# Two gated layers on one Trainium2 core: the down bias as a selector product in the expert loop, and a merge that sums four rows as two wide halves

## The chip, the cores and the metric

One NeuronCore of a Trainium2 chip runs the whole program. The metric is the device time of one execution in microseconds. TensorE is PE in the profile, VectorE DVE, ScalarE ACT, GpSimd POOL, and SyncE, which here issues DMAs only, SP.

## The reference, cut to what matters

```python
x = x + tanh(g_xattn[0]) * L0_xattn(layernorm(x), ...)   # long convolution, 8 x 8 heads
x = x + tanh(g_ffn[0])   * L0_ffn(layernorm(x), ...)     # 2048 tokens, 32 experts, top 4
x = x + tanh(g_xattn[1]) * L1_xattn(layernorm(x), ...)   # attention to ctx_2048 with a mask
x = x + tanh(g_ffn[1])   * L1_ffn(layernorm(x), ...)     # 32 experts, top 8 with a threshold

# L0_ffn, per token and chosen expert e
gate = min(x @ w_gate[e] + b_gate[e], 7);  up = clip(x @ w_up[e] + b_up[e], -7, 7)
out_e = ((up + 1) * gate * sigmoid(1.702 * gate)) @ w_down[e] + b_down[e]
y = sum over the 4 chosen experts of weight_e * out_e
```

The change concerns `b_down` (32 rows of 256) and the sum over the four chosen experts.

## The kernel before, in words

There are 2048 tokens of 256 elements: 16 tiles of 128 rows. The stages follow one another: the convolution (to about 142 us of the span), routing of layer 0 (`prepare(0)`, to 180), its expert loop (`experts(0)`, 183 to 410), the merge with layer 1's attention (410 to 505), routing of layer 1, its expert loop (540 to 756), and the output.

**The first expert loop.** Tokens are gathered by expert into tiles of 128 rows; two tiles make a pair, and one step of the loop (`by_tiles`) works on several pairs at once, each a few steps behind the last. A trip that is not fixed is a hardware loop of two steps; six or fewer steps drain the pipeline. There are 40 pairs here. Every engine has its own `step(v, ...)`, and its order in it is the order of its queue:

- VectorE (L1561): `mark(v)`, `index(v-1)` (where the rows of a pair are), `first_half(v-4)` (clamps of gate and up, L1525 and L1528), `weigh(v-6)` (L1553 to L1559: the down product leaves PSUM, times the routing weight, as two L1557; it then counts `y`), `second_half(v-4)` (L1535, L1538).
- TensorE (L1078): it loads the experts' numbers (L1085), then `find_rows(v-1)` (L1018), `x_turn(v-3)` (L1027), `gate_up(v-4)` (L1050, L1052), `h_turn(v-5)` (L1060), `down(v-6)` (L1074). `gate_up` adds the input biases as a product of a one-hot matrix `sel` (the columns of `eye2` that belong to a tile's expert) with `in_bp`. `down(v)` writes `bank[6 + p]`, p the parity of v, and waits until `y` of the pair two before is counted (L1065).
- ScalarE (L806): `x_turned(v-3)`, `sigmoid(v-4)`, `h_turned(v-5)`, `keep_weights(v-2)`, which also makes `sel` (L781).
- GpSimd (L602): `gather(v-1)` (L582) and `add_rows(v-6)` (L595), two indirect DMAs each. A scatter writes a weighted row to `y_table`, four slots to a token.

Ahead of the loop TensorE waits for `s_bias` at 3 and then runs four warm-up products (`keep_warm(4)`).

**The merge.** When all scatters have landed, SP loads `y_rows` from `y_table` in eight pieces of 1 MB, one per pair of token tiles, and between them the context rows `memory` in two pieces of 1 MB, ahead of pieces 1 and 5 (L365 to L370). TensorE turns the routing weights `cw` (16 products, L1114), ScalarE copies them (L824), and per pair two products `cw^T @ down_b` (L1122) give the weighted down bias. GpSimd writes `home_rows` (L646) and sums the four rows of a token in three adds of 512 elements a partition (L629). VectorE adds the bias from PSUM (L1596) and the sum (L1599), then takes statistics. GpSimd turns them into scales, ScalarE normalises (L835), and the attention of the pair follows: turn_x, scores, mask_scores (L1635 to L1641), exponent (L848), turn_attn (L1149), readout (L1157), the add of the readout (L1621), statistics (`v2`), scales(2), the second normalisation, and the router of layer 1.

## Time and profile before

| what | value |
|---|---|
| runs (3) | 775.7 us median, 775.14 to 776.54 |
| profiled execution | 774.35 us, its span 772.6 us |
| granted TensorE clock, mean over the span | 0.921 of full speed |
| TensorE busy | 608.2 us, 79% |
| VectorE busy | 506.0 us, 65% |
| GpSimd busy | 506.9 us, 66% |
| ScalarE busy | 241.1 us, 31% |

The profile is of one execution. Its times count from the start of the span; the shares are means over stages that differ much, so that each stage has to be read by itself. A matmul's end is modelled, and register loads and waits are not busy time: in the chain of waits they stand as "DVEq" (an engine's queue) and "issue".

### The profile page before, as it was taken

What the parts mean: (1) busy time and instruction counts of PE and PEld (TensorE: products, weight loads), DVE (VectorE), ACT (ScalarE), POOL (GpSimd) and SP (SyncE); (2) the same over time, 40 slices, a digit from 0 to 9 for tenths busy, and PEclk for the clock granted to TensorE, in tenths of its full rate; (3) what the DMA queues carried; (4) which work ended last, traced back from release to release, by engine and by line L of the source; (5) the groups of instructions that cost most, each with busy time, mean ns of one, the idle gap of its engine ahead of it and who ended that gap; (6) DMA issues with size and microseconds to landing.
All of it is one profiled execution on the core that took longest, in us unless ns stands there. A gap on an engine that the chain in (4) does not pass through costs nothing.

```text
span 772.6 us, 13938 instructions
## 1 busy us (share of the span) xinstructions
PE 608.2 (79%) x3096; PEld 465.4 (60%) x3097; DVE 506.0 (65%) x1523; ACT 241.1 (31%) x785; POOL 506.9 (66%) x497
## 2 busy tenths in 40 slices
PE   4989999676877788787774776677999999999920
PEld 1444554643766666666652555534799888888820
DVE  5999998596777877878851566266556555555212
ACT  4441120140533334334321454302343333333200
POOL 5889996043677777777764986102468888888750
PEclk9999999898999999999986599568999999999985
DMA  8990003553232322222327933741244444444448
GB/s 280 398 382 0 1 10 154 152 147 79 76 103 76 96 74 82 82 83 90 96 84 297 401 138 126 243 112 38 63 76 77 79 81 80 72 78 74 74 45 326
DMA packets 49522, 96.98 MB, mean 126 GB/s; under 512 B 16964, under 2 KB 38085, under 8 KB 47184
## 3 DMA queue, kind: packets, MB, share of 16 engines
q1 hardware_dynamic: 30256, 62.35, 23.2%
q0 software_dynamic: 19200, 34.21, 20.1%
q8 instruction: 14, 0.23, 0.1%
q14 instruction: 20, 0.16, 0.1%
q10 hardware_dynamic: 32, 0.02, 0.0%
HBM read 71.65 MB, written 32.01 MB: 134 GB/s over the span
## 4 chain that ended last, share of the span: by engine, by line
DVE 25%; PE 19%; issue 19%; POOL 14%; DMA 13%; DVEq 5%; ACT 3%; SPq 1%; POOLq 0%; ACTq 0%
DMA acc<-X,idx_y 5%; PE bank L1043 4%; DVE scratch L1557 3%; DVEq L302 2%; POOL X L582 2%; DMA X<-table,idx_x 2%; POOL fold L514 2%; PE bank L1069 2%; POOL acc L598 2%; DVE xn L1508 2%; DVE found L1511 2%; POOL X L507 2%; PE bank L1052 2%; DVE vT L1535 1%; DMA wts<-y_table 1%
## 5 line engine op out<-in xcount | busy, mean ns | idle before, releaser
L598 POOL DMA_INDIRECT acc<-X,idx_y x60 | 95.5, 1592 | 25.1 <-issue 13.1
L582 POOL DMA_INDIRECT scratch<-table,idx_x x80 | 83.7, 1046 | 32.4 <-issue 22.1
L595 POOL DMA_INDIRECT y_table<-scratch,idx_y x80 | 80.6, 1008 | 28.0 <-issue 16.5
L902 PE MATMUL bank<-scratch,toep 128*128 128x512 f32 x192 | 88.7, 608 | 5.2 <-POOL scratch L498 2.5
L1043 PE MATMUL bank<-wts,scratch 128*128 x480 | 85.0, 330 | 2.2 <-issue 1.6
L1052 PE MATMUL bank<-wts,scratch 128*128 x320 | 81.9, 384 | 0.0
L582 POOL DMA_INDIRECT X<-table,idx_x x60 | 62.8, 1046 | 28.7 <-issue 14.9
L1043 PEld LDWEIGHTS bank<-wts,scratch 128*128 128x128 f32 x480 | 77.3, 190 | 7.0 <-issue 6.9
L902 PEld LDWEIGHTS bank<-scratch,toep 128*128 128x128 f32 x192 | 34.9, 193 | 48.3 <-issue 34.0
L1052 PEld LDWEIGHTS bank<-wts,scratch 128*128 128x128 f32 x320 | 55.9, 193 | 5.6
L1069 PE MATMUL bank<-wts,scratch 96*128 x240 | 56.7, 379 | 0.2 <-issue 0.2
L1018 PE MATMUL bank<-big,toep 128*128 x160 | 27.9, 297 | 28.3 <-DVE scratch L1516 18.3
L788 ACT ACTIVATE vT<-fold 128x256 f32<-128x256 f32 x40 | 16.7, 416 | 106.2 <-DVE fold L1525 106.2
L1557 DVE TENSOR_SCALAR X<-bank,X 128x256 f32<-128x256 f32 x60 | 26.3, 480 | 34.1 <-PE bank L1069 34.1
L1018 PEld LDWEIGHTS bank<-big,toep 128*128 128x128 f32 x160 | 21.2, 189 | 43.1 <-issue 43.0
L1069 PEld LDWEIGHTS bank<-wts,scratch 96*128 96x128 f32 x240 | 43.2, 190 | 5.2 <-issue 0.4
L776 ACT ACTIVATE X<-X (+1 forms) x120 | 24.6, 205 | 68.8 <-DMA X<-table,idx_x 67.1
L1497 DVE TENSOR_SCALAR toep<-iota_f,base,starts 16x128 f32<-16x128 f32 x80 | 26.5, 391 | 27.3 <-issue 27.3
L1074 PE MATMUL bank<-wts,mixed 128*128 x160 | 42.3, 389 | 0.0
L1298 DVE TENSOR_TENSOR prod<-bank,cols 128x512 f32<-128x512 f32 x64 | 40.9, 679 | 0.3 <-PE bank L902 0.3
L1013 PEld LDWEIGHTS bank<-big,scratch 128*128 128x128 f32 x240 | 32.1, 196 | 11.0 <-issue 9.8
L1013 PE MATMUL bank<-big,scratch 128*128 x240 | 33.2, 282 | 6.4 <-DVE scratch L1492 5.2
(258 smaller groups left out, 1353.5 us busy)
## 6 DMA issues: line engine op xcount, KB each, us to landing
wts<-in_experts SPq DMA_DIRECT2D x4, 3072.0 KB, 20.5
wts<-in_experts SPq DMA_DIRECT2D x4, 2560.0 KB, 9.4
wts<-y_table SPq DMA_DIRECT2D x8, 1024.0 KB, 13.0
table<-big SPq DMA_DIRECT2D x8, 512.0 KB, 3.1
cols<-in_ctx_cols SPq DMA_DIRECT2D x4, 512.0 KB, 8.4
big<-in_ctx_rows SPq DMA_DIRECT2D x4, 512.0 KB, 9.3
wts<-rev SPq DMA_DIRECT2D x4, 512.0 KB, 10.2
acc<-no_row SPq DMA_DIRECT2D x1, 2048.0 KB
```

The costliest lines, as they stand in the source:

```text
L582: g.indirect_dma_start(out=xt[:, p, t, :], out_offset=None, in_=table[m], in_offset=bass.IndirectOffsetOnAxis(ap=idx_x[:, p, t:t + 1], axi ...
L595: g.indirect_dma_start(out=y_table, out_offset=to, in_=y[:, p, t, :], in_offset=None, bounds_check=end, oob_is_err=False).then_inc(s[f"sc{ ...
L598: g.indirect_dma_start(out=acc[t], out_offset=to, in_=y[:, p, t, :], in_offset=None, bounds_check=end, oob_is_err=False, compute_op=ALU.add)\
L902: mm = t_.matmul(bank[n][:, :], toep[:, p, (lh - k) * P:(lh - k + 1) * P], kv[:, p, k, half * 512:(half + 1) * 512], start=(k == 0), stop= ...
L1013: mm = t_.matmul(bank[1][:, t * WT:(t + 1) * WT], marks_2[:, p, t, u, :], big[:, ds(e[n] * WT, WT)], start=(u == 0), stop=(u == 1))
L1018: mm = t_.matmul(bank[1][:, t * WT:(t + 1) * WT], marks[:, p, t, :], big[:, ds(e[t] * WT, WT)], start=True, stop=True)
L1043: mm = t_.matmul(bank[2 + p][:, t * 2 * P:t * 2 * P + 2 * I], xT_2[:, p, t * KB + k, u, :], wts[:, ds(e[n] * width + k * 2 * I, 2 * I)], s ...
L1052: mm = t_.matmul(dst, xT[:, p, (t * KB + k) * P:(t * KB + k + 1) * P], wts[:, ds(e[t] * width + k * 2 * I, 2 * I)], start=False, stop=(k = ...
L1069: mm = t_.matmul(bank[6 + p][:, t * D:(t + 1) * D], hT_2[0:I, p, t, u, :], wts[0:I, ds(e[n] * width + 4 * I, D)], start=(u == 0), stop=(u ...
L1074: mm = t_.matmul(bank[6 + p][:, t * D:(t + 1) * D], hT[0:I, p, t, :], wts[0:I, ds(e[t] * width + 4 * I, D)], start=True, stop=True)
L1298: v.tensor_tensor(prod[:, lh, half * 512:(half + 1) * 512].rearrange("p (n j) -> p n j", j=G), bank[n][:, :].rearrange("p (n j) -> p n j", ...
L1557: last = v.tensor_scalar(y[:, p, t, :], bank[6 + p][:, t * D:(t + 1) * D], wt_rows[:, ds(2 * v_ + t, 1)], None, ALU.mult)
```

## The change

The down bias enters in the expert loop. `down_pair` holds `down_b` (rounded in rows 0 to 31, the rest of each value in rows 32 to 63, so that the one-hot columns of `eye2`, which have a one in both halves, add them) and beside it 256 columns of zeros, which also serve as `no_row`. `down_bias(v)` opens the bank of pair v with a product of 512 columns (bias of tile 0, zeros for tile 1), adds a product of 256 columns for tile 1, and `down(v)` accumulates on it. `sel` is made one step later, in its own function `select`, with its own loading of the experts' numbers, and is free again after `down_bias` (counted by `db`). `down_b` is loaded in the routing stage, rounded on ScalarE after `tab_i`, and its rest is made on VectorE after `prepare(0)`; TensorE waits for `s_bias` at 5. In the merge the turned routing weights, the bias products and their add are gone; GpSimd adds rows 2 and 3 to rows 0 and 1 in one add of 1024 elements a partition, VectorE adds the two sums to X. `home_rows` moves behind the first scales. The first half of `memory` goes to `prod`, loaded as the loop starts; the second is loaded behind piece 4, as before.

```diff
-        down_b = sb("down_b", [P, D])
+        down_pair = sb("down_pair", [P, 2, D], fp32r)
+        down_b, no_row = down_pair[:, 0, :], down_pair[:, 1, :].bitcast(fp32)
 # SP, experts(0)
+                    for n in range(2):
+                        sp.dma_start(down_raw[n * NE:(n + 1) * NE, :], down_bias0).then_inc(s_par2, 16)
                     moved = x_moved.rearrange("(t i b) d -> b i t d", t=NT, i=G)
...
                 sp.wait_ge(N[m]["tab"], 2)
+                if m == 0:
+                    sp.wait_ge(s_bias, 5)
+                    sp.dma_start(memory[0], ctx_batch[0:NB // 2, :, :].rearrange("b s d -> s b d")).then_inc(s_mem[0], 16)
 # ScalarE, end of prepare(0), and the loop
+                if m == 0:
+                    act.wait_ge(s_par2, 16 * 8)
+                    a.activation(down_b[0:2 * NE, :], down_raw, ACT.Copy).then_inc(s_bias, 1)
-                    if m == 0:
-                        wait(act, s["gu"], v - 1)
-                        for t in range(2):
-                            last = a.activation(sel[:, p, t, :], eye2[:, ds(e[t], 1)].to_broadcast([P, P]), ACT.Copy)
-                        last.then_inc(s["sel"], 1)
+                def select(v, p):
+                    e = experts_of(ACTIVATION, v)
+                    wait(act, s["db"], v - 1)
+                    for t in range(2):
+                        last = a.activation(sel[:, p, t, :], eye2[:, ds(e[t], 1)].to_broadcast([P, P]), ACT.Copy)
+                    last.then_inc(s["sel"], 1)
...
+                    if m == 0 and due(v, over, 3):
+                        select(v - 3, 1 - p)
 # TensorE, the loop
-                    pe.wait_ge(s_bias, 3)
+                    pe.wait_ge(s_bias, 5)
...
                 def down(v, p, e):
                     pe.wait_ge(s["htc"], v + 1)
-                    wait(pe, s["y"], v - 1)
                     if m == 1:
+                        wait(pe, s["y"], v - 1)
...
-                                       wts[0:I, ds(e[t] * width + 4 * I, D)], start=True, stop=True)
+                                       wts[0:I, ds(e[t] * width + 4 * I, D)], start=False, stop=(t == 1))
+                def down_bias(v, p):
+                    wait(pe, s["y"], v - 1)
+                    t_.matmul(bank[6 + p][:, :], sel[:, p, 0, :], down_pair[:, :, :], start=True, stop=False)
+                    mm = t_.matmul(bank[6 + p][:, D:2 * D], sel[:, p, 1, :], down_b[:, :], start=False, stop=False)
+                    mm.then_inc(s["db"], 1)
...
+                    if m == 0 and due(v, over, 5):
+                        down_bias(v - 5, 1 - p)
                     if due(v, over, 1):
                         find_rows(v - 1, 1 - p, of(1))
 # VectorE, after prepare(0)
+            dve.wait_ge(s_bias, 4)
+            v.tensor_tensor(down_b[NE:2 * NE, :], down_raw[NE:2 * NE, :], down_b[NE:2 * NE, :].bitcast(fp32),
+                            ALU.subtract).then_inc(s_bias, 1)
 # the merge: GpSimd, VectorE
+            def sum_rows(q, p):
+                two = y_rows[:, 2 * q:2 * q + 2, :, :]
+                pool.wait_ge(s_sums[q], 16)
+                g.tensor_tensor(two[:, :, 0:2, :], two[:, :, 0:2, :], two[:, :, 2:4, :], ALU.add).then_inc(C["hm"], 1)
...
+                if w == 0:
+                    scales(1)(0, 0)
+                    sum_rows(1, 1)
+                    g.tensor_copy(home_rows, home_f[:, :].unsqueeze(2).to_broadcast([P, NT, NE])).then_inc(C["home"], 1)
+                    continue
+                pairs(w, (sum_rows, -1), (scales(1), 0), (scales(2), 2))
...
-                link(v.tensor_tensor(two, two, bank[1][:, :], ALU.add))
-                dve.wait_ge(C["hm"], 3 * q + 4)
+                dve.wait_ge(C["hm"], q + 1)
-                v.tensor_tensor(by_two, by_two, y_rows[:, 2 * q:2 * q + 2, 0, :], ALU.add).then_inc(C["add"], 1)
+                link(v.tensor_tensor(by_two, by_two, y_rows[:, 2 * q:2 * q + 2, 0, :], ALU.add))
+                v.tensor_tensor(by_two, by_two, y_rows[:, 2 * q:2 * q + 2, 1, :], ALU.add).then_inc(C["add"], 1)
```

## Rows read from the trace of the kernel before

**Rows 1.** The chain of waits from 300 to 345 us: share of each line.
```profile
by line: issue 24.2%; DVEq L302 12.0%; DVE scratch L1557 11.9%; DVE xn L1508 7.7%; DVE found L1511 7.7%; DVE vT L1535 6.9%; DVE toep L1497 4.3%; DVE seek L1506 3.2%; DVE fold L1525 3.1%; DVEq L273 2.7%; DVE skipv L1538 2.2%; DVEq L1553 2.1%
```
**Rows 2.** Timeline (start, length, what, idle time before): evictions of pairs 0 and 33.
```profile
204.90 0.88 DVE L1557 TENSOR_SCALAR scratch<-bank,scratch 128x256 f32<-128x256 f32 x2
...
379.95 0.87 DVE L1557 TENSOR_SCALAR scratch<-bank,scratch 128x256 f32<-128x256 f32 x2
```
**Rows 3.** Timeline, TensorE in one step of the loop.
```profile
289.83 0.52 PEld L1018 LDWEIGHTS bank<-big,toep 128*128 128x128 f32 x4 [1.84 <-issue]
...
290.71 0.19 PEld L1050 LDWEIGHTS bank<-in_bp,sel 128*128 128x128 f32 x1
...
292.57 0.36 PEld L1060 LDWEIGHTS bank<-ident,skipv 128*128 128x128 f32 x2
...
293.00 1.03 PE L1074 MATMUL bank<-wts,mixed 128*128 x4
```
**Rows 4.** Timeline, one warm-up pass of 512 columns.
```profile
183.35 0.19 PEld L889 LDWEIGHTS bank<-ones 128*128 128x128 f32 x1 [0.24 <-issue]
```
**Rows 5.** Timeline, from product to eviction, and from eviction to TensorE.
```profile
383.69 1.03 PE L1074 MATMUL bank<-wts,mixed 128*128 x4
...
384.88 0.88 DVE L1557 TENSOR_SCALAR scratch<-bank,scratch 128x256 f32<-128x256 f32 x2 [0.28 <-PE bank L1074]
...
404.25 0.88 DVE L1557 TENSOR_SCALAR scratch<-bank,scratch 128x256 f32<-128x256 f32 x2
...
405.18 4.77 PEld L1114 LDWEIGHTS bank<-ident,fold 128*32 128x32 f32 x32 [2.17 <-DVE scratch L1557]
```
**Rows 6.** Timeline, VectorE from an eviction to the next step's first clamp.
```profile
290.02 0.87 DVE L1557 TENSOR_SCALAR scratch<-bank,scratch 128x256 f32<-128x256 f32 x2
...
294.37 0.42 DVE L1525 TENSOR_SCALAR fold<-bank 128x256 f32<-128x256 f32 x1
```
**Rows 7.** Timeline before the loop, and the chain of waits' longest piece there.
```profile
178.15 0.41 DVE L1467 TENSOR_TENSOR in_bp<-in_b,in_bp 32x256 fp32r<-32x256 f32 x1
...
179.56 0.18 DVE L1480 COPY starts<-bank 16x32 f32<-16x32 f32 x1
...
178.72 5.65 PE bank L889 x8
```
**Rows 8.** Timeline in the drain, and the chain's last transfer of the loop.
```profile
398.60 0.88 DVE L1557 TENSOR_SCALAR scratch<-bank,scratch 128x256 f32<-128x256 f32 x2 [0.56 <-PE bank L1074]
...
407.69 2.35 DMA y_table<-scratch,idx_y
```
**Rows 9.** Timeline at the merge's head; groups by form of GpSimd adds (busy, mean ns).
```profile
414.89 0.61 POOL L646 COPY wts<-home_f 128x512 f32<-128x512 f32 x1 [6.21 <-DMA wts<-y_table]
...
426.31 1.09 ACT L835 ACTIVATE toep<-X,shift,rstd 128x256 f32<-128x256 f32 x2 [15.47 <-POOL shift L640]
...
L629 POOL TENSOR_TENSOR wts<-wts 128x512 f32<-128x512 f32 x24 | 33.1, 1378 | 4.0 <-DMA wts<-y_table 2.3 <-POOL wts L646 0.2
L498 POOL TENSOR_TENSOR scratch<-vT,cols 128x1024 f32<-128x1024 f32 x16 | 32.4, 2025 | 6.1 <-ACT vT L670 5.9 <-issue 0.3
```
**Rows 10.** Timeline, the end of the statistics after the readout, two pairs.
```profile
446.67 0.25 DVE L1608 BATCH_NORM_AGGREGATE mv<-stats 128x2 f32<-128x6 f32 x2
...
454.41 0.25 DVE L1608 BATCH_NORM_AGGREGATE mv<-stats 128x2 f32<-128x6 f32 x2
```
**Rows 11.** Timeline, a short VectorE operation alone and beside a GpSimd sum.
```profile
448.03 0.17 DVE L1641 TENSOR_SCALAR smax<-smax 128x2 f32<-128x2 f32 x1
...
465.15 4.35 POOL L629 TENSOR_TENSOR wts<-wts 128x512 f32<-128x512 f32 x3
...
465.23 1.20 DVE L1641 TENSOR_SCALAR smax<-smax 128x2 f32<-128x2 f32 x1
```
**Rows 12.** Busy time by stretch: bounds, length, each engine (times), granted TensorE clock, DMA, GB/s.
```profile
438.00:442.00 4.00, 3.78 (x12) 2.88 (x12) 2.00 (x7) 1.54 (x4) 3.38 (x9) 0.50 0.95 408
...
450.00:454.00 4.00, 3.40 (x23) 2.79 (x24) 3.10 (x11) 2.96 (x9) 3.75 (x4) 1.00 0.66 215
```

More of the change, by code:

```diff
@@ L254, in bass_flamingo_gated_two_layers_kernel @@
         N = [sems(f"N{m}", "xn tr xa l e0 e1 mk df cw tot tt fd ev pd tb tp tab tbl tbw"
-                  + (" cwp cwt rk xv" if m == 0 else "")) for m in range(2)]
+                  + (" rk xv" if m == 0 else "")) for m in range(2)]
         M = [sems(f"M{m}", "mark fnd fx ix ir ld0 ld1 tx wr xt gu sig h ht htc dn y sc0 sc1"
-                  + (" sel gmin umin gs" if m == 0 else " x init")) for m in range(2)]
-        C = sems("C", "hm bd add v1 r1 xn tr xa s sb e at atc ro x v2 r2")
+                  + (" sel gmin umin gs db" if m == 0 else " x init")) for m in range(2)]
+        C = sems("C", "hm home add v1 r1 xn tr xa s sb e at atc ro x v2 r2")
         rev = nc.dram_tensor("rev", (NT, P + D), fp32, kind="Internal").ap()
@@ L426, in _ @@
                 load_experts(1, experts1, (quarter,))
[L427 removed]
+            sp.wait_ge(C["home"], 1)
             home_of = table[1][:, :].rearrange("(p t) n -> p t n", t=NT)
@@ L1110, in _ @@
             experts(0)
-            for t in range(NT):
-                c, n = divmod(t, TPC)
-                mm = t_.matmul(bank[c][0:NE, n * P:(n + 1) * P], cw[:, t * NE:(t + 1) * NE], ident[:, :], start=True, stop=True)
-                if n == TPC - 1:
-                    mm.then_inc(N[0]["cwp"], 1)
-            pe.wait_ge(N[0]["cwt"], NCH)
-            def bias(q, p):
-                wait(pe, C["add"], q)
-                for j in range(2):
-                    mm = t_.matmul(bank[1][:, j * D:(j + 1) * D], lgT_all[:, (2 * q + j) * P:(2 * q + j + 1) * P], down_b[:, :],
-                                   start=True, stop=True)
-                mm.then_inc(C["bd"], 1)
             def turn_x(q, p):
@@ L1177, in route @@
                 mm.then_inc(N[1]["l"], 1)
-            for w in range(-1, NQ + 3):
-                pairs(w, (turn_attn, 2), (turn_route, 3), (readout, 2), (turn_x, 1), (route, 3), (scores, 1), (bias, -1))
+            for w in range(NQ + 3):
+                pairs(w, (turn_attn, 2), (turn_route, 3), (readout, 2), (turn_x, 1), (route, 3), (scores, 1))
             prepare(1)
```

45 lines of the change are left out of this document (11 added, 34 removed).

## The prediction

> **What bounds the kernel now.** I read the page for the stages, then the chain of waits over a quiet stretch of the first expert loop. It runs on VectorE: eviction L1557, L1508, L1511 and register loads L302 lead it, and no GpSimd piece is in it [rows 1]. The evictions of the first and the 34th pair start 204.90 and 379.95 us into the span [rows 2]: (379.95 - 204.90) / 33 = 5.305 us per step. TensorE has room in that step: with nothing missing it runs from its first weight load at 289.83 to the end of the last down product at 293.00 + 1.03 = 294.03, so 4.20 us [rows 3]. Slack: 5.305 - 4.20 = 1.1 us.
>
> **The new wait, and why it is the forecast.** TensorE's step v will begin with down_bias(v-5), ahead of find_rows. It writes the whole bank that held the product of pair v-7, and so waits for y of v-7. That product is the last thing TensorE did in step v-1. Before, down(v-6) at the end of step v waited for y of v-8, a step old. Now nothing of step v (find_rows, x_turn, gate_up, h_turn, down are all queued behind) starts until VectorE has emptied what step v-1 ended with. That is a closed loop:
>
> - TensorE's step as now: 4.20 us [rows 3].
> - down_bias itself: a moving pass of 512 columns and one of 256. The trace has no 512-column pass of this type; a 512-column fp32 pass of the warm-up takes 0.19 + 0.24 = 0.43 us [rows 4], and the ten 256-column passes of gate_up take 292.57 - 290.71 = 1.86 us [rows 3], 0.19 each. Lowest: 3 x 0.19 = 0.56. Highest: each of the three 256-column parts as dear as a warm-up pass, 3 x 0.43 = 1.29. I take 0.43 + 0.21 = 0.64, as the warm-up pass is the only row of that width.
> - Product to eviction: L1074 ends 383.69 + 1.03 = 384.72, L1557 starts 384.88: 0.16; the two evictions 0.88; then to TensorE 0.05 (404.25 + 0.88 = 405.13 to 405.18) [rows 5].
>
> Sum: 4.20 + 0.64 + 0.16 + 0.88 + 0.05 = **5.93 us** per step, 0.625 more than 5.305. Times 33: **+20.6 us**. Ends: 5.85 (+18) and 6.55 (+41). Does anything else in the new step bind later? VectorE, after an eviction, finished second_half, mark and index and started the next L1525 at 294.37, 3.5 us after 290.02 + 0.87 = 290.89 [rows 6]; gate_up will end 0.05 + 0.64 + (292.57 - 289.83) = 3.4 us after it and a few tenths of modelled tail, so VectorE is about level with it and is no longer the bound. The two clamps and the index between L1525 and L1557 then run beside h_turn and down (294.03 - 292.57 = 1.46). GpSimd gets 5.93 us for four indirect DMAs that now fit in 5.3.
>
> ScalarE: the two `sel` copies only move, but take a register load of their own behind keep_weights; sel of v-4 is needed over 1.5 us after the step's head, and ScalarE is idle for most of a step. Taken as 0; without that cover some 0.3 to 0.5 us a step, inside the high end.
>
> **The stage's ends.** Start: TensorE waits for s_bias at 5 before its four warm-up products. Now L1467 releases it at 178.15 + 0.41, and the warm-up is on the chain from 178.72 for 5.65 us [rows 7]. The new subtraction stands after L1480 (179.56 + 0.18) and is of L1467's size: done at 180.15, and the warm-up, with the first find_rows behind it, shifts by 180.3 - 178.72, so **+1.5**. Ends: +0.4 (the subtraction alone, if the warm-up is not what is late) and +2. Fill: the first eviction directly follows the product, so one down_bias shows: **+0.7**.
> Drain: the six steps after 379.95 take 404.25 - 379.95 = 24.3 us; the last two, 404.25 - 398.60 = 5.65 [rows 2, 5, 8], are chains through second_half and h_turn and stay. The four before become 5.93, 5.5 and 5.5 (no find_rows) and 5.1 (no x_turn either), as the two together take 290.71 - 289.83 = 0.88 [rows 3] and I give each half: 22.0 + 5.65 = 27.65, **+3.3**.
> End of the scatters: GpSimd is behind now; the last eviction ends at 405.13, the last scatter starts at 407.69 and lands at 410.04 [rows 5, 8], 4.9 later. With slower evictions it has caught up: one scatter's 1.3, then 2.35: 3.7. **-1.2**. The 16 cw transposes and 4 copies stood beside this landing and are worth 0.
> SP: the two down_raw loads stand ahead of the x_moved writes; what SP has to do next of importance, the table's routing weights, waits for VectorE, and that hides them: 0. Without that cover they delay the table and so the first gather by two issues, which the high end holds. The memory[0] load runs beside the loop's start, ahead of the gathers; 0 to +1.
> Stage: 1.5 + 0.7 + 20.6 + 3.3 - 1.2 = **+24.9 us**.
>
> **The merge.** The first rows are there at 414.89; the first normalisation starts at 426.31 [rows 9]. In between stand home_rows, three sums, and then two sums of the next pair that wait for a transfer behind which 1 MB of memory was queued. New: one sum, two VectorE adds, statistics, scales. The wide sum has 1024 elements per partition; L629 takes 1.38 for 512 and L498 2.03 for 1024 [rows 9]: between 2.0 and 2.8, I take 2.45. Then 2 x 0.7 + 0.1 + 1.0 (statistics) + 1.7 (scales): 414.89 + 6.7 = 421.6 against 426.3, **-4.6**.
> Steady pairs: GpSimd loses a third of its work, yet little comes of it. v2 of one pair to v2 of the next is 454.41 - 446.67 = 7.74 us [rows 10]; scales(2), normalise, exponent, turn_attn, readout and the readout's add follow one another in it, none of which is edited. So 0 per pair.
> Port locking goes against the change. L1641 takes 0.17 us at 448.03, but 1.20 at 465.23 when it comes 0.08 us after a GpSimd sum: it ends at 466.43, where the first of the three sums does (465.15 + 1.3) [rows 11]. A 2.45 us sum can hold VectorE for as long, and both of add_rows' adds now read SBUF twice; one did before. I give back 2.0 of the 4.6 (one such block at the head; ends 0 and 6): merge **-2.6**.
> The Trainium skill, "SBUF — State Buffer" (SBUF: two separate sides), says that a VectorE operation with two SBUF inputs and a GpSimd operation that reads SBUF take the shared pair of ports exclusively, for the whole instruction. The rows at 465 agree. By that rule in full, each second add sits out each wide sum, and the merge would end near 0 or above.
>
> **Sum.** 774.35 (the profiled run, span 772.6) + 24.9 - 2.6 = 796.65. The runs' median is 775.7, 1.35 higher, so **798.0 us**.
>
> **Rivals.**
> 1. *The wait fits into TensorE's slack* (faster). For: slack is 1.1 us, the hand-over 0.16 + 0.88 + 0.05 = 1.09; if down_bias disappeared in TensorE's gaps the loop stays at 5.3. Against: a moving pass can't be free when the head of the step is what everything waits for. It decides from 1.1 us between down and find_rows. Then 1.5 for the start, -1.2 for the scatters, -4.6 in the merge: 775.7 - 4.3 = 771.4. Chance 0.09.
> 2. *Half bound.* Hand-over and bias together cost only about 0.25 us a step beyond the slack (shorter latencies than modelled ends say): 33 x 0.25 = 8, ends +4, merge -4: about 784. Chance 0.08.
> 3. *The merge loses as well.* At 438 to 442 us TensorE was granted 0.50 (1.2 GHz) and 3.78 us busy with 12 matmuls, 0.32 each; at 450 to 454 it had 1.00 and 3.40 for 23, 0.15 each [rows 12]. Four bias matmuls a pair leave this stretch. If the clock stays low for it, the six matmuls of turn_attn and readout in the pair's chain cost 6 x 0.17 = 1.0 us more, 5 to 6 pairs: +6; or the wide sums block VectorE once a pair, +0.6 each. Then 803 to 812; or the same time from a dearer down_bias. Chance 0.13.
> 4. *The change doesn't do what it says* (fewer sums but the same landing): then the merge is 0 and the loop as forecast, 800.6; part of the forecast.
>
> **How the numbers follow.** The forecast has 0.70 and its own range is 789 to 806. The 8-in-10 range takes in the half-bound case's upper part and the merge's loss: 785 to 811. A measurement here tells 0.2% (1.6 us) from no change. Faster by that: rival 1, 0.09. Within: 0.02, a point on the way from it to rival 2. Slower: 0.89.
>
> **What would show it.** Right: evictions L1557 5.9 us apart; TensorE's first product of each step (down_bias) released by VectorE L1557; the chain through the stage alternating TensorE and L1557; gate_up's releasee L1525 waiting for TensorE; the first product 1.5 us later; first normalisation of the merge some 6.7 us after the first rows, pairs still 7.7 to 8 apart; some VectorE adds of 2 us or more beside the wide sum. Wrong: intervals of 5.3 with VectorE and L302 still on the chain, or a merge period near 6.

## The result and the profile after

The changed kernel takes **801.65 us** (median; 799.77 to 802.09), the kernel before 775.73 us beside it: 1.033 times as long, 95% interval 1.031 to 1.035. The prediction was 798.0 us, with a range of 785 to 811. The profiled execution of the changed kernel took 801.71 us, its span 800.0 us; before 774.35 and 772.6. What lies outside the span is unchanged (1.7 us), so the 27.4 us between the spans are to be found inside.

The page of the changed kernel, first the engines, then the chain of work that ended last:

```profile
PE 613.0 (77%) x3112; PEld 472.5 (59%) x3113; DVE 516.7 (65%) x1524; ACT 244.7 (31%) x782; POOL 496.3 (62%) x481
...
PE 45%; DVE 19%; issue 12%; DMA 11%; POOL 7%; ACT 3%; DVEq 2%; SPq 0%; POOLq 0%; ACTq 0%
```

No engine's busy time grew by more than 11 us (VectorE's by 10.7), yet the time grew by 27. TensorE is busier by 4.8 us (608.2 before) and leads the chain. The chain of waits of the changed kernel in the stretch of [rows 1]:

```profile
by line: PE bank L1053 23.0%; issue 11.8%; PE bank L1075 11.7%; DVE scratch L1553 10.2%; PE bank L1082 6.7%; PE bank L1019 6.0%; PE bank L1028 5.8%; PE bank L1051 3.2%; PE bank L1061 2.9%; DVEq L301 2.3%; DVE xn L1504 1.9%; DVE found L1507 
```

VectorE's index lines and register loads led it before. Now it is TensorE's gate_up (L1053) and down (L1075), with the eviction (L1553) and down_bias (L1082) between them. VectorE's index lines (L1504, L1507) have not gone: the pieces of this chain, in order of time, run through them in two of the seven steps from 305 to 345 us (308.93 to 314.09 is one), so the loop through VectorE is about as long as TensorE's. The timeline of the changed kernel (start, length, what, idle time before it), one step of the loop:

```profile
303.34 0.50 PE L1082 MATMUL bank<-down_pair,sel 128*128 128x512 f32 x1 [1.13 <-DVE scratch L1553]
...
303.68 0.53 PEld L1019 LDWEIGHTS bank<-big,toep 128*128 128x128 f32 x4
...
306.86 1.03 PE L1075 MATMUL bank<-wts,mixed 128*128 x4
...
308.05 0.88 DVE L1553 TENSOR_SCALAR scratch<-bank,scratch 128x256 f32<-128x256 f32 x2 [0.28 <-PE bank L1075]
...
308.98 0.51 PE L1082 MATMUL bank<-down_pair,sel 128*128 128x512 f32 x1 [1.09 <-DVE scratch L1553]
```

From 303.34 to 308.98 is one step, 5.64 us. TensorE stands idle for 1.09 us of it, waiting for the eviction of the product that it has just finished. Over the stage, 41.5 us of TensorE's idle time lie in front of L1082's 40 products, all put down to L1553.

The evictions of pairs 0, 33 and the last one, and the last scatter's issue [rows 2, 5, 8]; then the merge: the first wide sum, the first normalisation [rows 9], and the end of the merge, the reduction after the router's last logits:

```profile
212.09 0.88 DVE L1553 TENSOR_SCALAR scratch<-bank,scratch 128x256 f32<-128x256 f32 x2 [0.26 <-PE bank L1075]
...
398.48 0.88 DVE L1553 TENSOR_SCALAR scratch<-bank,scratch 128x256 f32<-128x256 f32 x2 [0.27 <-PE bank L1075]
...
425.56 0.88 DVE L1553 TENSOR_SCALAR scratch<-bank,scratch 128x256 f32<-128x256 f32 x2
...
428.61 0.98 POOL L596 DMA_INDIRECT y_table<-scratch,idx_y  x1 [0.30 <-issue]
...
435.90 2.34 POOL L626 TENSOR_TENSOR wts<-wts 128x1024 f32<-128x1024 f32 x1 [6.31 <-DMA wts<-y_table]
...
442.62 1.09 ACT L836 ACTIVATE toep<-X,shift,rstd 128x256 f32<-128x256 f32 x2 [20.12 <-POOL shift L636]
...
530.84 0.63 DVE L1363 TENSOR_REDUCE row<-bank 128x16 f32<-128x512 f32 x1
```

These marks divide the span of every kernel of this study into the same parts. One row is one profiled execution; the marks are read from its timeline.

| kernel | first find_rows to first eviction | step (mean of 33) | last scatter to first normalisation | from there to the router's reduction | the rest (layer 1) |
|---|---|---|---|---|---|
| before | 20.7 | 5.305 | 18.6 | 79.4 | 266.9 |
| after | 25.8 | 5.648 | 14.0 | 88.2 | 269.2 |
| e1_bias_late | 24.3 | 5.720 | 14.0 | 90.2 | 267.6 |
| e2_wait_only | 25.8 | 5.612 | 14.1 | 88.7 | 278.6 |
| e3_merge_only | 20.7 | 5.299 | 14.1 | 88.8 | 280.4 |
| e4_select_first | 23.0 | 5.643 | 14.0 | 88.9 | 267.0 |
| e5_warm | 25.9 | 5.650 | 14.0 | 86.0 | 267.0 |
| e6_vector_sums | 23.9 | 5.650 | 14.6 | 83.2 | 267.3 |
| e7_bias_mid | 25.5 | 5.725 | 13.9 | 88.4 | 268.9 |
| e8_all | 21.3 | 5.301 | 14.6 | 83.0 | 267.0 |
| e9_mid_select | 21.3 | 5.298 | 13.9 | 89.6 | 268.5 |
| e10_all_warm | 21.4 | 5.319 | 14.7 | 79.4 | 267.5 |
| e11_before_vector_sums | 20.7 | 5.307 | 13.5 | 81.7 | 266.7 |
| e12_split_sum | 25.8 | 5.652 | 14.2 | 86.4 | 268.0 |

From before to after: first find_rows +2.0 (184.21 to 186.25), fill +5.2, 33 steps +11.3 (33 x 0.343), drain +2.8 (24.3 to 425.56 - 398.48 = 27.1), last scatter after last eviction -0.4, together +20.9. Then the merge's head -4.6, the rest of the merge +8.9, layer 1 +2.2. Sum +27.4. From the first rows of the merge (435.90) to the first normalisation (442.62) 6.7 us pass, 11.4 before [rows 9].

Layer 1 is edited in none of these kernels. With the same number of scatters it still takes 266.7 to 269.2 us, so of a total that lies 4 us under the changed kernel's up to 2.5 us can come from there, and the columns say more than the totals.

### The profile page after: what moved, and what is told of

Same layout as the page of the kernel before. It is cut to its first block, busy times and chain, and to the rows that moved or that the text cites. A ratio compares the mean times of both kernels' runs of the same rounds, so it can differ in the third digit from the quotient of the medians.

```text
span 800.0 us, 13959 instructions
## 1 busy us (share of the span) xinstructions
PE 613.0 (77%) x3112; PEld 472.5 (59%) x3113; DVE 516.7 (65%) x1524; ACT 244.7 (31%) x782; POOL 496.3 (62%) x481
## 4 chain that ended last, share of the span: by engine, by line
PE 45%; DVE 19%; issue 12%; DMA 11%; POOL 7%; ACT 3%; DVEq 2%; SPq 0%; POOLq 0%; ACTq 0%
PE bank L903 7%; PE bank L1053 7%; PE bank L1044 5%; DMA acc<-X,idx_y 5%; PE bank L1075 3%; PE bank L1070 3%; DVE scratch L1553 3%; PE bank L1028 3%; DMA X<-table,idx_x 2%; PE bank L1153 2%; PE bank L1082 2%; PE bank L1019 2%; PE bank L1014 2%; POOL acc L599 1%; PE bank L913 1%
## 5 line engine op out<-in xcount | busy, mean ns | idle before, releaser
L1053 PE MATMUL bank<-wts,scratch 128*128 x320 | 82.3, 386 | 0.0
L1053 PEld LDWEIGHTS bank<-wts,scratch 128*128 128x128 f32 x320 | 55.9, 193 | 5.5
L1082 PE MATMUL bank<-down_pair,sel 128*128 128x512 f32 x40 | 20.4, 511 | 41.5 <-DVE scratch L1553 41.5
L1553 DVE TENSOR_SCALAR X<-bank,X 128x256 f32<-128x256 f32 x60 | 26.3, 480 | 34.0 <-PE bank L1070 34.0
L1493 DVE TENSOR_SCALAR toep<-iota_f,base,starts 16x128 f32<-16x128 f32 x80 | 27.7, 390 | 25.4 <-PE bank L1019 20.9
L1082 PEld LDWEIGHTS bank<-down_pair,sel 128*128 128x128 f32 x40 | 7.6, 190 | 56.8 <-DVE scratch L1553 56.7
L1075 PE MATMUL bank<-wts,mixed 128*128 x160 | 41.1, 380 | 0.0
L1553 DVE TENSOR_SCALAR scratch<-bank,scratch 128x256 f32<-128x256 f32 x80 | 35.0, 479 | 8.4 <-PE bank L1075 7.6
```

Source lines behind the costliest of these rows:

```text
L1053: mm = t_.matmul(dst, xT[:, p, (t * KB + k) * P:(t * KB + k + 1) * P], wts[:, ds(e[t] * width + k * 2 * I, 2 * I)], start=False, stop=(k = ...
L1075: mm = t_.matmul(bank[6 + p][:, t * D:(t + 1) * D], hT[0:I, p, t, :], wts[0:I, ds(e[t] * width + 4 * I, D)], start=False, stop=(t == 1))
L1082: t_.matmul(bank[6 + p][:, :], sel[:, p, 0, :], down_pair[:, :, :], start=True, stop=False)
L1553: last = v.tensor_scalar(y[:, p, t, :], bank[6 + p][:, t * D:(t + 1) * D], wt_rows[:, ds(2 * v_ + t, 1)], None, ALU.mult)
```

## Experiments

The theory at the start was the prediction's: the wait at the head of TensorE's step costs the loop. Its rival: the bias products cost it by themselves, wherever they stand. For the merge: its own new sums, or a state that the slower loop leaves behind.

**e1_bias_late.** The first of two ways to take the wait off the head of TensorE's step.

```
                     if m == 0 and due(v, over, 5):
-                        down_bias(v - 5, 1 - p)          # head of the step
...
                     gate_up(v - 4, p, of(4))
+                    if m == 0 and due(v, over, 5):
+                        down_bias(v - 5, 1 - p)
```

> The changed kernel with down_bias(v-5) called behind gate_up(v-4) instead of at the head of TensorE's step; the same two products, the same wait. Theory A (the loop's cost is the closed ring product, eviction, head of the next step): behind gate_up the wait finds the eviction long done, so evictions come 5.3 us apart again instead of 5.65, bound by VectorE as before the change; 33 steps give back 11 us and the drain 2 to 3, about 788 us. Theory B (the loop is slower because TensorE has 0.35 us more to do in each step, wherever it stands): evictions stay 5.6 to 5.7 us apart and the time stays near 801.

Measured: 802.28 us (801.08 to 802.44), ratio 1.034 (1.031 to 1.037). The total is where theory B had it; the step is 5.72 us, longer still. The wait for the eviction is gone, but another has taken its place, on ScalarE's selector:

```profile
319.81 0.51 ACT L786 ACTIVATE sel<-eye 128x128 fp32r x2 [0.44 <-issue]
...
320.70 0.36 PE L1051 MATMUL bank<-in_bp,sel 128*128 128x256 f32 x1 [1.13 <-ACT sel L786]
```

gate_up's first product waits 1.13 us for the `sel` copies. It does not wait because the bias products now free the selector's buffer later: of the 16 copies from 300 to 345 us none waits for TensorE, and their 3.8 us of idle time before them are all "issue". ScalarE simply reaches select late, behind the sigmoid, the turned values and keep_weights. So the run refutes neither theory: it took TensorE's loop away and uncovered one through ScalarE. The runs e7 and e9 below settle it.

**e2_wait_only.** The two bias products of down_bias are left out, and so is the down bias from the output; the wait stays at the head. `sel` is freed by gate_up.

```
                     wait(pe, s["y"], v - 1)
-                    t_.matmul(bank[6 + p][:, :], sel[:, p, 0, :], down_pair[:, :, :], start=True, stop=False)
-                    mm = t_.matmul(bank[6 + p][:, D:2 * D], sel[:, p, 1, :], down_b[:, :], start=False, stop=False)
...
-                    wait(act, s["db"], v - 1)
+                    wait(act, s["gu"], v - 1)
```

> The changed kernel without the two bias products (the down bias is left out of the computation); the wait for y stays at the head of TensorE's step, and sel is freed by gate_up as before the change. Theory A: the ring without its products is 4.20 + 0.16 + 0.88 + 0.05 = 5.29 us, level with VectorE's 5.3; TensorE's head still waits for L1553 at about 1.1 us a step and the chain of waits still changes between TensorE and VectorE, 787 to 789 us. Theory B: the same interval, but the chain is VectorE's alone, with register loads on it, as before the change.

Measured: 811.3 us (810.5 to 812.1), ratio 1.046 (1.042 to 1.050), against all expectation. Two readings. First, 9 to 12 us of this are not of the edit: without the down bias other tokens go to other experts in layer 1. Its scatters, from the page of e2_wait_only (times, busy us, mean ns, idle before):

```profile
L599 POOL DMA_INDIRECT acc<-X,idx_y x64 | 102.5, 1602 | 24.6 <-issue 13.2
```

are 64, in the kernels that add the bias 60, and layer 1 takes 278.6 us instead of 267 to 269. Only what lies ahead of the router can be compared. There the last scatter starts at 427.31, 1.3 us earlier than in the changed kernel: in 38 steps the products' 0.34 us each gave back next to nothing. Second, where the 0.34 us went. The timeline of e2_wait_only:

```profile
306.03 1.03 PE L1075 MATMUL bank<-wts,mixed 128*128 x4
...
307.22 0.88 DVE L1550 TENSOR_SCALAR scratch<-bank,scratch 128x256 f32<-128x256 f32 x2 [0.28 <-PE bank L1075]
...
308.33 0.52 PEld L1019 LDWEIGHTS bank<-big,toep 128*128 128x128 f32 x4 [1.68 <-issue]
...
309.81 0.88 DVE L1490 TENSOR_SCALAR toep<-iota_f,base,starts 16x128 f32<-16x128 f32 x2 [0.92 <-PE bank L1019]
...
311.67 1.03 PE L1075 MATMUL bank<-wts,mixed 128*128 x4
```

TensorE's loop still fills the whole step: product to eviction 0.16 us (306.03 + 1.03 = 307.06 to 307.22), the evictions 0.88, then 0.23 to find_rows (308.10 to 308.33), and 4.37 from there to the end of the next down product (311.67 + 1.03 = 312.70), together 5.64. The theory had 0.05 and 4.20 for the last two, the changed kernel has 0.05 to down_bias and 303.68 to 307.89, 4.21, from find_rows on. So 0.18 and 0.16 us came back in TensorE's own step when the products went. The chain of waits names TensorE too, and shows "issue", under which register loads stand, in front of find_rows:

```profile
by line: PE bank L1053 28.1%; PE bank L1075 13.7%; issue 13.3%; PE bank L1019 11.0%; DVE scratch L1550 9.8%; PE bank L1028 6.8%; PE bank L1051 4.3%; PE bank L1061 3.6%; DVEq L301 1.2%; DVE xn L1501 1.0%; DVE found L1504 1.0%; DVEq L1550 0.9
```

That the bias products had run while registers were loaded, and so cost next to nothing in this loop, fits these rows; no run takes it apart. VectorE closes a second loop through the same wait: its index chain for the next pair can't begin before find_rows (it is idle for 0.92 us at 309.81), and find_rows stands behind VectorE's own eviction. How long that loop would be by itself no run shows; in the changed kernel it is on the chain in two steps of seven.

**e3_merge_only.** The loop and its start as before; the down bias is added nowhere; only the merge is the new one, with memory's first half loaded early.

```
-                    if m == 0 and due(v, over, 5):
-                        down_bias(v - 5, 1 - p)
...
+                    wait(pe, s["y"], v - 1)              # in down, as before
...
-                                       wts[...], start=False, stop=(t == 1))
+                                       wts[...], start=True, stop=True)
```

> Only the merge of the change: the first expert loop and its start are as before the change, nothing is done for the down bias (it is left out of the computation). Loop: evictions 5.3 us apart. Theory C (the new merge itself is the slower one, by a lower granted clock and by VectorE held up by the wide sums): the stretch from the first y_rows load to the router's last logits is about 100 us against 95.5 before, so 775.7 + 4.4 = 780 us. Theory D (the merge is no worse, the loss comes from how the new loop hands over to it): 93 us for that stretch, as forecast, and 773 us.

Measured: 793.17 us (792.9 to 793.58), ratio 1.023 (1.020 to 1.025), far above both theories' totals. Again 64 scatters in layer 1, which alone gives 13.5 of the 19 us. Up to the router: the step is 5.30 us, the last scatter starts at 408.46 (before 407.69), the first normalisation is 4.5 us nearer to it than before, and then 88.8 us pass instead of 79.4. So the loss in the merge is the new merge's own and no after-effect of the loop.

**e4_select_first.** select ahead of keep_weights on ScalarE; everything else as changed.

```
+                    if m == 0 and due(v, over, 3):
+                        select(v - 3, 1 - p)
                     if due(v, over, 2):
                         keep_weights(v - 2, p)
-                    if m == 0 and due(v, over, 3):
-                        select(v - 3, 1 - p)
```

> The changed kernel with select(v-3) ahead of keep_weights(v-2) in ScalarE's step. Theory E (in the fill of the loop gate_up waits for sel, because select stands behind keep_weights, which waits for a gather to land): the first eviction comes at about 208 us of the span instead of 212.1, the rest of the loop is unchanged at 5.65 us a step, about 798 us. Theory F (the fill is late because of the bias products and the low clock there): the first eviction stays at 211 to 212, and the time at 801.

Measured: 797.58 us (795.59 to 799.23), ratio 1.028 (1.025 to 1.031), 4 us less than the changed kernel. The step stays at 5.64; the fill falls from 25.8 to 23.0. Theory E is half right: the first eviction is at 210.53 us, not at 208, as find_rows came 1.3 us later in this execution. Up to the last scatter the profile is 2.4 us ahead of the changed kernel's, and 2.2 of the rest lie in layer 1, which the edit doesn't touch. In the changed kernel the first gate_up finds no selector, since select stands behind keep_weights and that waits for a gather to land:

```profile
195.93 0.31 ACT L778 ACTIVATE scratch<-scratch 128x2 f32 x2 [1.12 <-DMA scratch<-table,idx_x]
...
196.67 0.51 ACT L786 ACTIVATE sel<-eye 128x128 fp32r x2 [0.42 <-issue]
...
197.32 0.55 PE L1051 MATMUL bank<-in_bp,sel 128*128 128x256 f32 x1 [0.34 <-ACT sel L786]
```

**e5_warm and e6_vector_sums** divide the merge's loss between the two causes that the prediction's third rival named. e5 gives TensorE two idle products per pair where the bias products were, e6 takes the sums from GpSimd.

```
# e5: in TensorE's merge
+            def fill(q, p):
+                for j in range(2):
+                    t_.matmul(bank[1][:, j * D:(j + 1) * D], ones, ident (twice), start=True, stop=True)
# e6: in add_rows; POOL's wide sum is left out
+                dve.wait_ge(s_sums[q], 16)
+                for r in range(RANKS):
+                    v.tensor_tensor(by_two, by_two, y_rows[:, 2 * q:2 * q + 2, r, :], ALU.add)
```

> The changed kernel with one addition: in the merge, TensorE gets two idle products of 256 columns per pair of tiles (ones times identity, into the bank the bias products used before). Theory G (the merge is longer because TensorE, without its bias products, is granted a lower clock: 0.56 in 430 to 470 us and 0.65 in 470 to 534 us, against 0.65 to 0.81 before): the clock comes back to about 0.75 and the 102.2 us from the last scatter's issue to the router's last reduction fall by 4 to 8 us; total 794 to 798 us. Theory H (it is longer because VectorE's small smax operation, 0.17 us alone, waits out POOL's wide sum, up to 2.35 us on the chain in every pair): the smax rows stay at 1.5 to 2.4 us, the stretch stays within 2 us of 102; total 800 to 803 us.

> The changed kernel with the merge's sums all on VectorE: four additions of 128x512 (0.69 us each) in the place of POOL's wide one (2.34 us) and two of VectorE's. Theory H (VectorE stands still while POOL's wide sum runs): the smax operation falls back to about 0.2 us, which gives 1.2 to 2 us per pair of tiles for six or seven pairs, and the head loses 2.34 us and gains 1.4 us; VectorE's 1.4 us more per pair lie beside the exponents and the read-out. The stretch from the last scatter to the router's last reduction falls from 102.2 to about 91 to 94 us; total 790 to 794 us. Theory G (the clock): the stretch falls by no more than the 1 us of the head; total 799 to 802 us.

Measured: e5 797.43 us (795.25 to 798.27), ratio 1.027 (1.024 to 1.030); e6 795.62 us (793.48 to 797.16), ratio 1.026 (1.023 to 1.029). Both gain. Windows of the changed kernel and of e5 (bounds, length, busy time of TensorE, its weight loads, VectorE, ScalarE, GpSimd; granted clock; DMA share; GB/s):

```profile
470.00:500.00 30.00, 17.78 (x90) 15.50 (x90) 21.05 (x52) 13.86 (x36) 15.44 (x27) 0.70 0.23 88
```

```profile
470.00:500.00 30.00, 19.94 (x102) 16.66 (x102) 19.26 (x52) 14.84 (x39) 16.44 (x27) 0.83 0.23 88
```

More products and a higher granted clock, and the merge behind the first normalisation is 2.2 us shorter (88.2 to 86.0), less than expected. Nor is that the clock's for certain: of the three long smax rows of the changed kernel (below) e5 has only two, 1.53 and 2.29 us, and the 2.2 us that one such row costs are gone with the third. In e6 it is 5.0 us shorter (83.2), no smax row is above 0.19 us, and the head got 0.6 us *longer* instead of 1 us shorter. There it is GpSimd that is held: GpSimd's first scale takes 0.57 us and the next 1.14 (0.24 and 0.72 in the changed kernel) beside VectorE's additions for the second pair. What e6 removes looks like this in the changed kernel (`smax` is the scaled row maximum that the exponent needs):

```profile
478.11 2.34 POOL L626 TENSOR_TENSOR wts<-wts 128x1024 f32<-128x1024 f32 x1
478.14 2.34 DVE L1639 TENSOR_SCALAR smax<-smax 128x2 f32<-128x2 f32 x1
```

An operation of two elements per partition, 0.17 us when alone [rows 11], takes 2.34 us, and the exponents, turn_attn and the read-out wait for it. Three of the eight pairs show it (1.53, 2.34, 2.36 us), and two VectorE operations take 2.72 us (the second addition of the second pair, L1597) and 1.31 us (L1614) where 0.69 and 0.16 are usual.

**e12_split_sum**, run last, asks whether it is the length of one instruction that VectorE waits out.

```
-                g.tensor_tensor(two[:, :, 0:2, :], two[:, :, 0:2, :], two[:, :, 2:4, :], ALU.add).then_inc(C["hm"], 1)
+                g.tensor_tensor(two[:, :, 0, :], two[:, :, 0, :], two[:, :, 2, :], ALU.add)
+                g.tensor_tensor(two[:, :, 1, :], two[:, :, 1, :], two[:, :, 3, :], ALU.add).then_inc(C["hm"], 1)
```

> The changed kernel with POOL's wide sum of 128x1024 in the merge written as two sums of 128x512, one behind the other: the same elements, the same data ready at about the same time (some 0.1 us later), each instruction half as long. Theory H (a VectorE operation that begins during a POOL sum ends with it, so the wait is at most one POOL instruction): no smax row above 1.3 us, against 1.53, 2.34 and 2.36 us before, and the stretch from the last scatter to the router's last reduction 1 to 4 us shorter than 102.2; total 798 to 801 us. Theory I (VectorE is slow because POOL's sums as a whole take the memory's bandwidth, whatever the length of one): smax rows of 1.5 to 2.4 us as before, the stretch within 1 us of 102.2, total 801 to 803 us.

Measured: 799.78 us (799.1 to 800.23), ratio 1.032 (1.029 to 1.035). The same elements, and the longest smax row is now 1.00 us:

```profile
487.90 1.26 POOL L627 TENSOR_TENSOR wts<-wts 128x512 f32<-128x512 f32 x1
488.19 1.00 DVE L1640 TENSOR_SCALAR smax<-smax 128x2 f32<-128x2 f32 x1
```

It ends at 489.19, the sum beside it at 489.16. Theory H holds: VectorE's operation ends with the GpSimd instruction that it met. The Trainium skill, "SBUF — State Buffer" (SBUF: two separate sides), says that the pair of ports which VectorE and GpSimd share goes to one of them for a whole instruction; e12's rows agree, and bandwidth shared by halves would not end both at one time. The merge behind the first normalisation gained 1.8 us. The granted clock of 470 to 500 us was 0.50 in this execution and 0.70 in the changed kernel's, so the two causes are not apart in this number.

**e7_bias_mid.** The bias products behind x_turn, ahead of gate_up: find_rows is free of the wait, and the selector is freed earlier than in e1.

```
                     x_turn(v - 3, 1 - p)
+                    if m == 0 and due(v, over, 5):
+                        down_bias(v - 5, 1 - p)
                     gate_up(v - 4, p, of(4))
```

> The changed kernel with the first expert loop's bias products moved from the head of TensorE's step to behind its x_turn, so ahead of gate_up: find_rows and x_turn no longer stand behind the wait for the eviction. Theory A2 (two loops bound the step at 5.6 us and both begin with the eviction's end standing ahead of find_rows: TensorE's own, and VectorE's, whose index chain waits for find_rows; behind gate_up, as tried before, the bias products freed the selector too late): both go, the step comes back to VectorE's 5.30 to 5.35 us, 0.3 us in each of 38 steps, 11 to 13 us; total 788 to 791 us. Theory B2 (the selector or another buffer becomes the next wait): the step stays at 5.6 to 5.75 us; total 800 to 803 us.

Measured: 803.68 us (802.83 to 804.98), ratio 1.036 (1.034 to 1.038). Theory A2 missed: the step is 5.73 us. The chain of waits of e7_bias_mid (start, length, what) shows who took over:

```profile
318.82 0.44 DVE fold L1521
319.53 0.50 ACTq L301
320.76 0.30 ACTq L301
321.40 0.30 ACT sel L786
321.70 0.33 issue
322.04 0.36 PE bank L1051
```

VectorE's clamp, ScalarE's sigmoid, keep_weights with its register loads, then select, then the next step's gate_up; the chain passes here in every second step. It is the chain of e1 over again, at the same step (5.72 us), with the products in another place, so the place of down_bias behind find_rows does not matter to it.

**e8_all** puts four edits together: e7's, e4's, e6's, and TensorE's warm-up pass ahead of the wait for the down bias instead of behind it.

> All edits in one: bias products behind x_turn, select ahead of keep_weights on ScalarE, TensorE's warm-up pass ahead of the wait for the down bias instead of behind it, and the merge's sums on VectorE. If the parts add up: 12 us from the step, 4 us from the selector's place, 2 us at the start, 9 us from the merge, so 801.7 less 27 us: 774 to 776 us, which is no change against the kernel before. If the parts share one cover (the same stall seen twice) or the clock in the merge falls with TensorE's idle time: 780 to 786 us.

Measured: 777.89 us (774.78 to 780.08, 10 runs), ratio 1.003 (1.0015 to 1.0041). That is 23.8 us less than the changed kernel, between the two forecasts. The profiled execution was the fastest of the ten, and its span is 27.0 us shorter, the 27 that were summed, but by other parts: 11.5 from the steps, 6.2 from fill and drain (4 expected), 2.5 at the start, 4.6 from the merge (9 expected) and 2.2 from layer 1, which no edit touches. That the sum fits this one execution is luck.

**e9_mid_select** has e7's and e4's edit and nothing else.

> The changed kernel with two edits of the first expert loop: bias products behind x_turn on TensorE, and select ahead of keep_weights on ScalarE. Nothing else. Theory A3 (in the version with the products behind x_turn alone, ScalarE's select was the next wait: gate_up of a step waits for the selector that ScalarE writes last in its own step, behind the sigmoid, the gate copy and its register loads; each of the two edits alone leaves the other loop): the step is 5.30 us as in the run with all edits, 12 to 13 us less over the loop; total 781 to 786 us. Theory B3 (the step of 5.30 us in the run with all edits came from the earlier warm-up pass, through the phase in which the steps run): step 5.6 us or more, total 797 us or more.

Measured: 783.64 us (782.17 to 785.31), ratio 1.010 (1.007 to 1.013): 18 us less than the changed kernel, where e7's edit alone had cost 2 us and e4's alone had given 4. Its evictions of pairs 0 and 33:

```profile
207.76 0.88 DVE L1553 TENSOR_SCALAR scratch<-bank,scratch 128x256 f32<-128x256 f32 x2 [0.21 <-PE bank L1075]
...
382.61 0.88 DVE L1553 TENSOR_SCALAR scratch<-bank,scratch 128x256 f32<-128x256 f32 x2
```

(382.61 - 207.76) / 33 = 5.298 us, the step of the kernel before, with the bias products still in it. The whole +11.3 us of the 33 steps come from where two pieces stand, not from the products; theory A3 holds.

**e10_all_warm** is e8 with e5's idle products. **e11_before_vector_sums** is the kernel before, its bias products kept, with the merge's three additions per pair on VectorE.

> The version with all edits (777.9 us) and TensorE's two idle products per pair of tiles in the merge. If clock and lock are two causes of their own: the clock of 430 to 500 us rises from 0.67 to 0.75 or more and the merge gets 2 to 4 us shorter; total 774 to 776 us, at or a little below the kernel before. If the clock mattered only by the phase of POOL's sum against the smax operation, which is gone here: 777 to 779 us.

> The kernel before (bias products in the merge) with the merge's three additions per pair of tiles moved from POOL to VectorE: four additions of 0.69 us beside the one of the bias. POOL's sums are the largest item of the chain in the merge before (12.3% of 440 to 475 us); the head loses some 3.9 us of POOL's sums and gains 2.1 us of VectorE's. If that chain gives way and VectorE has the room: merge 3 to 6 us shorter, total 770 to 773 us, faster than both kernels. If VectorE (2.1 us more in each pair) becomes the bound: 775 to 779 us.

Measured: e10 774.72 us (770.66 to 776.1, 12 runs), ratio 0.998 (0.996 to 1.000); e11 773.7 us (771.48 to 779.1, 12 runs), ratio 0.998 (0.996 to 1.0005). Both medians are below the kernel before, and neither interval is clear of 1, so no kernel of this study is shown to be faster than it. The median of e11 lies between its two forecasts: the merge's head is 5.1 us shorter than before, but the rest of the merge 2.3 us longer, so VectorE's additions are not free.

The stretch from the first normalisation to the router's last reduction, of the changed kernel, e9, e8 and e10 in this order:

```profile
442.62:530.84 88.22, 52.73 (x241) 45.09 (x242) 51.02 (x131) 36.58 (x89) 40.15 (x68) 0.64 0.56 206
```

```profile
425.05:514.64 89.59, 58.36 (x241) 50.53 (x242) 48.08 (x131) 36.70 (x89) 39.35 (x68) 0.56 0.56 203
```

```profile
423.02:506.04 83.02, 53.65 (x241) 45.93 (x242) 47.83 (x142) 36.37 (x89) 22.00 (x60) 0.64 0.59 215
```

```profile
425.03:504.39 79.36, 51.38 (x269) 41.72 (x270) 47.73 (x142) 36.16 (x89) 23.62 (x60) 0.82 0.62 225
```

The changed kernel and e8 have the same products (241 records) and the same granted clock, 0.64; in the merge they differ in who sums and in when GpSimd writes `home_rows`. Moving GpSimd's sums to VectorE is worth 88.2 - 83.0 = 5.2 us, and e6 (83.2 us) repeats it nearly. From e8 to e10 the idle products are added (269 records), the clock rises to 0.82, and another 3.7 us go (3.2 between the medians, of 10 and 12 runs). Then the stretch is at the 79.4 us of the kernel before. e9 has the sums of the changed kernel at a lower clock still, 0.56, and is 1.4 us longer, so the 6.6 us from e9 to e8 are not the sums alone.

## Why the prediction came out as it did, point by point

The prediction was slower by 22.3 us; the medians say 25.9. Its mechanism for the loop was right. Several of its terms were mis-sized, some in opposite directions, and that the total lies so near is in good part luck.

1. *The closed loop through the eviction*: right. TensorE's first product of each step is released by L1553. The e9 run shows the same products without that place in the step at 5.30 us.
2. *The term down_bias, 0.64 us*: mis-sized. From its weight load to find_rows' it is 303.68 - 303.34 = 0.34 us. The lower bound of 0.56 was too high as well; it was built from the mean of gate_up's ten passes, 0.19 each: a 256-column part of down_bias takes 0.11 (0.34 / 3), and no row of before had a 512-column product of this type. But the trace of before has the price for 256 columns. gate_up's ten passes are of two types: eight fp32 (L1052), and two fp32r (L1050), the type of down_bias. TensorE's timeline there:

```profile
290.94 1.03 PE L1052 MATMUL bank<-wts,scratch 128*128 x4
291.62 0.47 PE L1050 MATMUL bank<-in_bp,sel 128*128 128x256 f32 x1
291.92 1.02 PE L1052 MATMUL bank<-wts,scratch 128*128 x4
292.78 0.38 PE L1060 MATMUL bank<-ident,skipv 128*128 128x128 f32 x2
```

   Four fp32 passes take 292.78 - 291.92 = 0.86 from start to start, four and one fp32r 291.92 - 290.94 = 0.98. One fp32r pass is 0.12, and three of them 0.36. With 0.34 the sum is 4.20 + 0.34 + 0.16 + 0.88 + 0.05 = 5.63, measured 5.648. The loop cost +11.3 us, not +20.6: both the forecast and its lower end (+18) missed. (The upper end is 4.20 + 1.29 + 1.09 = 6.58 us, not 6.55.)
3. *"VectorE is about level with it and is no longer the bound"*: "about level" was right, "no longer the bound" was not: the chain of the changed kernel runs through VectorE's index lines in two steps of seven, as VectorE has a loop of its own through the same wait, by way of find_rows. The prediction had VectorE wait for gate_up alone. It changed the sum little, as TensorE's terms alone come to 5.63 of 5.648.
4. *The start, +1.5*: measured +2.0. The kernel before and e11, which are the same up to there, have their first find_rows at 184.21 and 185.86, so half a microsecond says nothing.
5. *Fill, +0.7, and "ScalarE: taken as 0"*: failed. The fill grew by 5.2 us. The selector moved from a place with two steps of slack to one with a step less and behind a gather's landing. The three kernels with down_bias behind x_turn and select first (e8, e9, e10) have a fill of 21.3 to 21.4 us, so nearly all of it is this order of work, with TensorE's clock in it: the granted clock of 196 to 200 us was 0.50 in the changed kernel (fill 25.8) and 1.00 in e6 (fill 23.9), whose loop is the same code. By these two executions 1.9 of the 5.2 us came with the lower clock; from e6 to e9, both at 1.00, the order of work is 2.6; and 0.6 remain, about the 0.7 that was forecast.
6. *Drain, +3.3*: measured +2.8. *Scatters, -1.2*: measured -0.4; GpSimd was no better caught up than before.
7. *The stage, +24.9*: measured +20.9.
8. *The merge's head, -4.6*: measured 18.6 to 14.0 us, -4.6, and right in its working: 6.7 us from the first rows to the first normalisation, forecast and measured. The wide sum takes 2.34 us (2.45 assumed).
9. *The port lock and the steady pairs, +2.0 and 0 per pair*: failed; measured +8.9 us over the pairs. The lock was taken as one block at the head, and there none shows. It came back later, in five operations, whose excess over their usual times is 8.9 us in all (1.36 + 2.17 + 2.19 for smax, 2.03 and 1.15); that this equals the +8.9 is chance, since the runs put 5.2 us on the sums and 3.7 on the clock. The rule of the Trainium skill, "SBUF — State Buffer" (SBUF: two separate sides), that the prediction quotes, read in full, had the merge "near 0 or above" and was nearer in number (-4.6 + 8.9 = +4.3), but not by what it was made to say here, that each second addition sits out each wide sum: of the eight second additions one did (2.72 us). What was held most was smax, which has one SBUF input; so has L1641 in the rows at 465 [rows 11], and these rows bear out the block, not a rule about two inputs.
10. *Rival 3* (the merge loses as well; 803 to 812) holds for the merge: its two mechanisms, the sums that hold VectorE and the clock, are both there. It gave a total above what was measured since the loop was priced too high. *Rival 1* is out: the step grew, by 0.34 us. *Rival 2* had 0.25 us a step, +8 us, and was nearer to the loop's +11.3 than the forecast's +20.6; but its reason, shorter hand-overs, is not what was found (0.16 + 0.88 + 0.05 us stood), and its 784 us are out.
11. *Layer 1, taken as unchanged*: +2.2 us. Kernels with the same layer-1 code and bias range from 266.7 to 269.2 us in this part, the changed kernel at the upper end. The cause was not looked for.

So 20.9 + 4.3 + 2.2 = 27.4, where the prediction had 24.9 - 2.6 = 22.3. The loop was 9.3 us too dear; the fill was 4.5, the merge 6.9 and layer 1 2.2 us too cheap. That these nearly cancel was not foreseen in the prediction. What stays open: why removing the products gave back so little in TensorE's own step (e2), why the clock fell in the fill of some executions and not of others, and what layer 1's 2.2 us are. The parts of the merge and of the fill rest on one profiled execution of each kernel.

## What to carry to other kernels

When a wait is put at the head of an engine's step, list every engine that gets its work from what is queued behind it: each may close a loop of its own through the wait. And a cure can uncover a loop that was hidden: clearing TensorE's head alone left ScalarE's selector (e1 and e7, 5.72 and 5.73 us), moving the selector alone left TensorE's wait (e4, 5.64 us), and only both together gave 5.30 us (e9). Two edits that each gain little or nothing can be worth 18 us together. A small copy that moves to a later place in its own engine's queue costs nothing only while its reader has slack, so count its buffers and the steps between writer and reader. When GpSimd's instructions are joined into fewer and longer ones, the longest stall of a short VectorE operation grows with them: smax, 0.17 us alone, takes up to 1.20 us before [rows 11], 2.36 us in the changed kernel and 1.00 us with the sum split (e12). When the trace has a product of the type whose price is sought, take the price from that type alone, not from a mean over two types.

## What the runs showed of the hardware beyond that

- From weight load to weight load, a 512-column and a 256-column fp32r product take 0.34 us together, both at full granted clock; one fp32 warm-up pass of 512 columns took 0.43 [rows 4].
- Not every VectorE operation is held by a GpSimd sum. In e9 the reduction ran its usual 0.42 us within the 2.35 us of the sum, and only the tensor_scalar behind it was held, until 474.40, when the sum had just ended (472.03 + 2.35 = 474.38):

```profile
472.03 2.35 POOL L626 TENSOR_TENSOR wts<-wts 128x1024 f32<-128x1024 f32 x1
...
473.08 0.42 DVE L1637 TENSOR_REDUCE smax<-scratch 128x2 f32<-128x256 f32 x1
...
473.53 0.87 DVE L1639 TENSOR_SCALAR smax<-smax 128x2 f32<-128x2 f32 x1
```

- Products whose result nobody reads can pay for themselves: two of 256 columns per pair, 16 in all, came with a granted clock of 0.82 instead of 0.64 over the stretch behind the first normalisation and 3.7 us less in it (e8 to e10).
- Nearly the same work does not always get the same clock. In 192 to 196 us the changed kernel and e6 were busy on TensorE for 1.94 and 2.00 us of 4; in the next 4 us they were granted 0.50 and 1.00.
